# Four weight parts, another queue for the queries and another order of splits at the begin of cross attention

### Which function is being tuned?

```python
q = _split_heads(query @ Wq + bq, b)      # query = layernorm(x): 128 x 512
k = _split_heads(key @ Wk + bk, b)        # key = value = ctx: 2048 x 512
v = _split_heads(value @ Wv + bv, b)
logits = jnp.einsum('bhqd,bhkd->bhqk', q, k) / jnp.sqrt(DEPTH)
logits = jnp.where(key_padding_mask, logits, -inf)
out = jnp.einsum('bhqk,bhkd->bhqd', jax.nn.softmax(logits), v)
x = x + out @ Wo + bo
```

### What does the change do?

The weights of keys and values are split in three parts each (group 0, group 1, groups 2 and 3) where there were two (group 0, groups 1 to 3). The low parts of the last two are subtracted by GpSimd. SyncE, not GpSimd, ships the first queries, behind the first half of the keys; the weights of the queries come in two halves. In the list, the splits of value block 1 and key block 2 go ahead of halves of context block 3, and the first two turns of head 0 go ahead of the loop over heads.

```diff
@@ cross_order
-    yield "weight", 2, 0
+    yield "weight", 3, 0
...
     yield "queries", 0, 0
+    yield from project("v", 0, 1)
+    yield "k_half", 0, 2
+    yield "k", 0, 2
     yield "context", 3, 0
-    yield "v_half", 0, 1
-    yield "v", 0, 1
+    yield from split("k", 0, 2)
+    yield "k_half", 0, 3
     yield "context", 3, 1
-    yield from split("v", 0, 1)
-    yield from project("k", 0, 2)
-    yield from project("k", 0, 3)
+    yield "v_half", 0, 2
+    yield "k", 0, 3
+    yield from split("k", 0, 3)
+    yield "v", 0, 2
     yield "weight", 1, 0
     yield "score", 0, 0
     yield "score", 0, 1
-    yield from project("v", 0, 2)
+    yield from split("v", 0, 2)
+    yield "v_half", 0, 3
+    yield "v", 0, 3
+    yield "weight", 2, 0
     yield "score", 0, 2
     yield "score", 0, 3
     yield "peak", 0, 0
-    yield from project("v", 0, 3)
-    yield "weight", 3, 0
+    yield "k_half", 1, 0
+    yield from split("v", 0, 3)
     yield "lanes", 0, 0
+    yield "weight", 4, 0
     yield "score", 1, 0
     yield "score", 1, 1
-    yield "k_half", 1, 0
+    yield "turn", 0, 0
     yield "k", 1, 0
+    yield "weight", 5, 0
     yield "score", 1, 2
+    yield "turn", 0, 1
+    yield "low", 0, 0
     yield "score", 1, 3
...
-            yield "turn", h, k
-            if h or k:
+            if h or k > 1:
+                yield "turn", h, k
+            if h or k > 1:
                 yield "low", h - (k == 0), (k - 1) % KC
@@ cross_attention
-    SPLITS = (("wk", 0, 1), ("wk", 1, G), ("wv", 0, 1), ("wv", 1, G))
+    SPLITS = (("wk", 0, 1), ("wk", 1, 2), ("wk", 2, G), ("wv", 0, 1), ("wv", 1, 2), ("wv", 2, G))
+    BY_POOL = (2, 5)
+    RAW_ENDS = {0: (0, 3), 1: (4,), 2: (1, 5)}
...
+            def load_queries(a):
+                cols = slice(D // 2 * a, D // 2 * (a + 1))
+                sp.dma_start(wqo[:, :, cols], t["wq"][:, :, cols]).then_inc(wq_in[a], 16)
...
             load_context(1)
-            sp.dma_start(wqo[:], t["wq"]).then_inc(wq_in, 16)
+            load_queries(0)
             load_context(2)
             load_context(3)
             load_weight(1)
@@ SyncE, behind the 12 transfers of keys of group 0, half k
                         if k == 0:
-                            load_weight(3)
+                            sp.wait_ge(q_lo, 1)
+                            ship_queries(nc.sync, 0)
+                            load_weight(2)
+                            load_weight(4)
                         else:
+                            load_weight(5)
+                            load_queries(1)
@@ GpSimd
                 elif kind == "queries":
                     if a == 0:
-                        pool.wait_ge(q_lo, a + 1)
-                        ship_queries(nc.gpsimd, a)
...
+                elif kind == "weight" and a in BY_POOL:
+                    raw, hi, lo = part(a)
+                    pool.wait_ge(w_hi[a], 1)
+                    nc.gpsimd.tensor_tensor(lo, raw, hi, ALU.subtract).then_inc(w_lo[a], 1)
...
                 elif kind == "low":
                     if low_by(a, k) == "pool":
                         pool.wait_ge(*s.drained("turn", a, k))
+                        if (a, k) == (0, 0):
+                            pool.wait_ge(w_lo[2], 1)
@@ ScalarE, ahead of a turn's exponentials
-                    if a == 0 and k == 0:
-                        for w in w_lo:
-                            act.wait_ge(w, 1)
+                    if a == 0 and k in RAW_ENDS:
+                        for i in RAW_ENDS[k]:
+                            act.wait_ge(w_lo[i], 1)
@@ VectorE
-                if kind == "weight":
+                if kind == "weight" and a not in BY_POOL:
```

More of the change, by code:

```diff
@@ L499, in cross_attention @@
         ctx_in, ctx_hi, ctx_lo = [sem(f"ctx_in{i}") for i in range(2 * KC)], sem("ctx_hi"), sem("ctx_lo")
-        wq_in, wo_in, norm_ready = sem("wq_in"), sem("wo_in"), sem("norm_ready")
+        wq_in, wo_in, norm_ready = [sem(f"wq_in{a}") for a in range(2)], sem("wo_in"), sem("norm_ready")
         q_hi, q_lo, q_in = sem("q_hi"), sem("q_lo"), [[sem(f"q_in{a}_{i}") for i in range(HG)] for a in range(2)]
@@ L545, in load_context @@
                     sp.dma_start(staged(kc, half), ctx_dram[kc, :, DC // 2 * half:DC // 2 * (half + 1)]).then_inc(ctx_in[2 * kc + half], 16)
+            def load_queries(a):
+                cols = slice(D // 2 * a, D // 2 * (a + 1))
+                sp.dma_start(wqo[:, :, cols], t["wq"][:, :, cols]).then_inc(wq_in[a], 16)
             load_weight(0)
             load_context(0)
-            load_weight(2)
+            load_weight(3)
             sp.dma_start(x, x_dram).then_inc(x_in, 16)
@@ L694, in _ @@
                         pe.wait_ge(*s.drained("latents", 0, 0))
-                        pe.wait_ge(wq_in, 16)
+                    pe.wait_ge(wq_in[a], 16)
                     for gl in range(2):
@@ L702, in _ @@
                     out = psum["P"][s.bank("k", a, k)] if half else bank("k", a, k)
-                    if a < 2 and k == 0 and not half:
+                    if a < G - 1 and k == 0 and not half:
                         pe.wait_ge(w_lo[a], 1)
@@ L714, in _ @@
                     out = psum["P"][s.bank("v", a, k)] if half else bank("v", a, k)
-                    if a < 2 and k == 0 and not half:
-                        pe.wait_ge(w_lo[2 + a], 1)
+                    if a < G - 1 and k == 0 and not half:
+                        pe.wait_ge(w_lo[3 + a], 1)
                     for i in range(BLOCK // P // 2 * half, BLOCK // P // 2 * (half + 1)):
```

### What does the profiler show before the change?

One profiled execution on the slowest core, in us unless ns is written; L12 is line 12 of the kernel. 1 busy time (PEld: TensorE's weight loads), 2 busy tenths in 40 slices (PEclk: granted clock), 3 DMA queues, 4 the chain that ended last, 5 costly groups with the idle time before them and its releaser, 6 DMA issues.

```text
span 366.6 us, 7438 instructions; the slowest of 8 cores (359.3 to 366.6 us)
## 1 busy us (share of the span) xinstructions
PE 334.3 (91%) x2972; PEld 231.4 (63%) x2994; DVE 237.6 (65%) x400; ACT 200.7 (55%) x309; POOL 182.3 (50%) x118
## 2 busy tenths in 40 slices
PE   8795779999999998886899989999999997997993
PEld 8572735896697587664696744654555554555982
DVE  0754675565666667856304469656988999677753
ACT  2543246766767775786143332752776776673600
POOL 6217005554565654544126800980499999765001
PEclk9998889999999999968588999999999999999997
DMA  6999331310330034998299999997999999920000
GB/s 151 288 289 204 93 71 45 89 45 17 79 96 9 22 96 116 198 255 259 88 277 338 341 338 341 342 311 232 291 337 333 343 348 333 358 106 1 3 2 29
DMA packets 17220, 68.89 MB, mean 188 GB/s; under 512 B 4684, under 2 KB 4876, under 8 KB 10786
## 3 DMA queue, kind: packets, MB, share of 16 engines
q1 hardware_dynamic: 16658, 68.13, 60.9%
q0 software_dynamic: 528, 0.28, 0.3%
HBM read 61.37 MB, written 0.26 MB: 168 GB/s over the span
## 4 chain that ended last, share of the span: by engine, by line
PE 36%; DVE 6%; POOL 4%; issue 2%; ACT 2%; DVEq 0%
PE ma_psV L244 6%; PE sa_bank L244 4%; POOL halves L216 4%; DVE halves L216 3%; PE ma_psY L53 3%; PE ma_psY L54 2%; PE ma_psY L55 2%; PE ma_quad L264 2%; PE ff_bank L244 2%; PE ma_psV L54 2%; PE ma_psV L55 2%; PE ma_psV L53 2%; PE ff_bank L53 2%; PE ff_bank L54 1%; PE ff_bank L55 1%
## 5 line engine op out<-in xcount | busy, mean ns | idle before, releaser
L630 POOL TENSOR_TENSOR xa_pT<-xa_probs,xa_pT 128x512 bf16<-128x512 f32 x55 | 64.2, 1168 | 71.2 <-ACT xa_pT L771 71.2
L216 POOL TENSOR_TENSOR halves<-raw,halves 128x2048 bf16<-128x2048 f32 x13 | 63.5, 4895 | 32.5 <-ACT halves L204 32.5
L204 ACT CAST halves<-raw 128x2048 bf16<-128x2048 f32 x25 | 47.5, 1903 | 16.9 <-PE ma_psV L55 9.5
L817 DVE TENSOR_REDUCE xa_row_max<-xa_psS 128x1 f32<-128x512 f32 x64 | 43.0, 687 | 20.1 <-PE xa_psS L656 20.1
L769 ACT ACTIVATE xa_probs<-xa_psT 128x512 f32<-128x512 f32 x64 | 38.0, 597 | 29.9 <-PE xa_psT L668 28.8
L53 PE MATMUL xa_psP<-halves,context 128*128 128x128 bf16 x256 | 45.9, 223 | 0.0
L54 PE MATMUL xa_psP<-halves,context 128*128 128x128 bf16 x256 | 45.7, 223 | 0.0
L55 PE MATMUL xa_psP<-halves,context 128*128 128x128 bf16 x256 | 45.7, 223 | 0.0
L216 POOL TENSOR_TENSOR halves<-context,halves 128x2048 bf16<-128x2048 f32 x7 | 34.1, 4889 | 22.2 <-DVE ma_pT L1284 18.0
L771 ACT ACTIVATE xa_pT<-xa_psT 128x512 bf16<-128x512 f32 x60 | 35.6, 593 | 0.0
L216 DVE TENSOR_TENSOR halves<-raw,halves 128x2048 bf16<-128x2048 f32 x12 | 32.4, 2702 | 1.6 <-ACT halves L204 1.6
(11 more groups left out here) (252 smaller groups left out, 751.6 us busy)
## 6 DMA issues: line engine op xcount, KB each, us to landing
raw<-in_stream SPq DMA_DIRECT2D x32, 1024.0 KB, 15.4
context<-in_stream SPq DMA_DIRECT2D x16, 1024.0 KB, 15.9
xa_k_lanes<-xa_k_hi SPq DMA_DIRECT2D x64, 64.0 KB, 2.0
xa_k_lanes<-in_ctx SPq DMA_DIRECT2D x4, 512.0 KB, 9.6
xa_v_parts<-in_ctx SPq DMA_DIRECT2D x4, 512.0 KB, 16.6
xa_k_lanes<-xa_k_lo SPq DMA_DIRECT2D x32, 64.0 KB, 2.0
xa_wqo<-in_xattn_wq SPq DMA_DIRECT2D x1, 1024.0 KB, 13.4
xa_wqo<-in_xattn_wo SPq DMA_DIRECT2D x1, 1024.0 KB, 7.3
```

The lines of the kernel that those rows point to most:

```text
L204: (self.nc.scalar.copy(hi, raw) if by == "act" else self.nc.gpsimd.tensor_scalar(hi, raw, 1.0, None, ALU.mult)).then_inc(self.high_done, 1)
L216: engine.tensor_tensor(lo, self.raw[i % self.slots], hi, ALU.subtract).then_inc(self.low_done[by], 1)
L630: nc.gpsimd.tensor_tensor(block_of(1, k), probs[:, k, :], block_of(0, k), ALU.subtract).then_inc(s.sem_low["pool"], 1)
L817: nc.vector.tensor_reduce(row_max[:, a % 2, k:k + 1], src, AX.X, ALU.max).then_inc(s.sem_drained["S", "dve"], 1)
```

### What were the times without the change?

| What | Value |
|---|---|
| median of 3 runs (lowest, highest) | 368.8 us (367.85, 389.45) |
| profiled execution, its own time | 368.41 us |
| its span on the slowest core (range of all cores) | 366.6 us (359.3 to 366.6) |
| TensorE busy, share of the span | 334.3 us, 91% |
| VectorE, ScalarE, GpSimd busy | 237.6, 200.7, 182.3 us |
| low part of a turn on GpSimd (128x512, L630), mean | 1168 ns |
| granted TensorE clock, 28.3 to 32, 32 to 34, 41.5 to 44, 53 to 55 us | 0.95, 0.50, 0.58, 0.50 |
| TensorE busy 62 to 80, 80 to 110, 110 to 140 us | 18.00, 29.83, 28.96 us |

### Did it help?

New time over old: 1.0212, so slower.

| What | Before | Changed |
|---|---|---|
| median (runs) | 368.56 us (6) | 376.22 us (6) |
| ratio to before, 95% interval | 1 | 1.0212 [1.0175, 1.0248] |
| profiled execution, span of its slowest core | 368.41, 366.6 us | 375.99, 374.2 us |
| TensorE busy | 334.3 us, 91% | 335.0 us, 90% |
| third score of head 0 starts, slowest core (mean of 8) | 41.5 us (41.0) | 50.3 us (48.6) |

The ratio is taken from the runs in which no die of the chip was slowed. The slowest core of both profiles is core 6; views without a core's name are of it. The key and value weights now come in six parts, three each, where there were four; "the last part" is that of the value weights for groups 2 and 3 (512 KB). TensorE does the same work, 0.7 us apart in busy time, so nearly all of the 7.6 us between the spans is waiting.

What follows compares the result with a forecast made beforehand. TensorE was taken to set the time, through the start of the first value product: about 57.5 us against 59.02, a gain of 1.5 us with little lost later. Forecast 367.2 us, range 363.5 to 370.5.

Steps and rivals of the forecast that it cites:

- First wait: TensorE's 3.73 us wait for the split of value block 1: key block 3 at about 31.4 us, not 32.0; gain 0.6 us.
- SyncE's time: Shipping the queries, 8.4 us, ends near 41 us on SyncE; the keys' second half starts there, not at 37.80 us.
- The wait for these keys: TensorE's 2.10 us wait for the second half of the keys stays; the last value block gives 2.7 us of products ahead.
- The turns and the last weight part: First turn some 5 us sooner; last weight part issued near 47.5 us, landing near 53; first value product about 57.5 us.
- everything later should shift with the first value product: TensorE is near 100% busy from about 57 to 140 us, so of the 1.5 us gain little is lost later.
- Half clock: TensorE runs some 3 us at half clock after each wait; in the slower case it follows the delayed keys, 371 us.
- The way to the other side: Longer SyncE queue delays keys and last weight by 3 us more, half clock follows, 371 us; over 2% slower: chance 0.04.

### Why was the prediction wrong?

The prediction was 367.2 us, 1.4 us under the kernel before; measured were 376.22 us, a ratio of 1.0212 [1.0175, 1.0248]. The main cause is the place of the weight loads in SyncE's queue (its order of issues): with the queries moved there, 768 KB of weights came right ahead of the second half of the first keys, and the last 512 KB right behind them. TensorE's wait for those keys, ahead of the third score of head 0, grew from 2.10 to 7.90 us on the slowest core, and as a mean of the cores the first value product started 4.5 us later.

- First wait: forecast, key block 3 starts at 31.4 us instead of 32.0. Measured 32.20 us. The chain behind the wait was sized rightly (3.0 us forecast, 3.06 measured), but key block 2 ended at 29.1 us and not at 28.3. Small, and it didn't matter.
- SyncE's time: forecast, the queries take it from 32 to near 41 us, and the keys' second half starts there. Measured 32.17 and 41.55 us: near enough. The 8.4 us that it took for the queries alone were misread, as the rows give 8.7 (84.77 to 93.49 us).
- The wait for these keys: forecast that it stays about as it was, as the last value block fills the time. This is the step that failed. The block did fill 2.98 us (2.7 forecast), but the step took the keys' time from issue to landing as unchanged. The last transfer that the third score needs took 2.0 us to land before and 7.4 us after. With the two loads put ahead of the queries instead, and the keys issued at 41.26 us, almost as in the changed kernel, the keys landed in time for a wait of 1.57 us. On the kernel before, one load of 768 KB moved just ahead of these keys took the wait from 2.7 to 4.7 us as a mean of the cores and the kernel to 1.0104 [1.006, 1.0148].
- The turns and the last weight part: forecast, the first turn comes 5 us sooner and the chain of the last part ends in a first value product at 57.5 us. The first turn came at 54.63 us, 2.2 us later than before (52.44), since the late keys stand ahead of it. The chain was seen rightly but mis-sized: 512 KB took 9.0 us to land, not 5.5, and were issued 1.6 us later than forecast. The 5.5 us lay between two loads of 3.6 and 7.2 us, though the same view of the kernel before had loads of 512 KB at 9.6 us and of 256 KB at 9.5. It is the second cause, hidden behind the first: with the weights ahead of the queries TensorE waited 4.16 us for it on the same core, and the kernel still took 372.94 us, a ratio of 1.0172 [1.0089, 1.0255]. With the queries back on GpSimd as well and the last part issued with the others, no core waited for it, the first value product started 2.5 us sooner than before the change, and the kernel took 368.57 us, a ratio of 1.0055 [1.002, 1.0091], well under the changed kernel's interval.
- That everything later should shift with the first value product, with little lost later, failed as well. 4.5 us at the first value product became 7.6 us at the end. 2.2 of them are lost by the last value product, where five cores, against one before, stand still for 1.4 to 3.4 us without a releaser while the next layer's 4 MB arrive. With that load held back until the last turn no core had the gap, and the stretch from the first to the last value product fell from 116.4 to 113.9 us. As a mean the gaps make up 1.4 of the 2.2 us. How many cores meet them changed from run to run, between one and five of eight with the load in place.
- Half clock, which the prediction feared, is no part of the loss at the begin: up to its first value product TensorE was busy for 23.3 us before and 23.7 us after.
- The way to the other side was named (a longer SyncE queue, keys and last weight 3 us later, 371 us). Its direction came true, but it left out the bytes ahead of the keys and was priced too low: 371 us is less than 2% above the kernel before and just outside the prediction's own range, so the 4% given to over 2% slower wasn't for it.

The Trainium skill, page "DMA: Bandwidth & Descriptors", section "Queues, rings and completion order", says that SyncE owns one ring on each of the 16 DMA engines and that on each of them descriptors are consumed in ring order. By that rule small transfers stand on each DMA engine behind the large ones issued before them from the same engine; the trace agrees in that the last needed key transfer took 7.4 us to land behind the loads and 2.0 without them. It doesn't tell waiting in a ring from sharing the DMA engines: the first key transfer landed near 47.2 us, ahead of both loads (near 48.0 and 49.6 us).

Open: whether another engine's queue for the loads would have spared the keys; 0.8 of the 2.2 us up to the last value product and the 0.9 us behind it; and how the 7.7 us in the timed runs split between the causes, as the intervals of the single repairs overlap. A kernel with both the last part early and the next layer's load held back was not run, so it isn't shown whether the new order could win.

### What carries over to other kernels?

Moving transfers to another engine's queue moves everything behind them, so list the queue anew, with bytes: a transfer that a critical wait hangs on arrives at its issue plus its time to land, and that time grows with the bytes issued shortly ahead of it. Issue large loads that are needed late behind small ones that are needed soon, but check as well whose in-order item waits for the last of them. When two late arrivals run side by side, repairing one shows the other, so an experiment on one of them can move the time little and still be right.

### What did the runs show of the hardware?

- TensorE stood still for 1.4 to 4.1 us, with nothing in the profile that held it, while a 4 MB load kept the DMA busy (a share of 93% or more in 17 of the 18 gaps of all profiles, 75% in one); with the load gone from that stretch (DMA at 6%) it didn't. All these gaps stand ahead of a turn near the end of cross attention. In nine of the ten gaps of 2.4 us or more a transfer of the profile's instruction queue falls inside the gap, in none of the eight shorter ones. This points to the engine's own instructions arriving late; that it was this transfer which TensorE waited for is inferred.
- The Trainium skill, page "Runtime: NRT & Kernel Launch", section "Instruction fetch mechanics", says that an engine fetches its next block of instructions through a DMA queue of its own, and that crossing a block is mostly hidden. The gap of 3.4 us under a full DMA, and its absence without the load, fit the first; as to the second, if the gaps are such crossings, they were not hidden here.
- A transfer of 64 KB between two on-chip tiles took 2.0 us from issue to landing, and 7.4 us when 768 KB of loads had been issued in the 2.3 us ahead of it.
- A load of 512 KB took 9.0 us from issue to landing in the changed kernel, more than the 7.2 us that 768 KB took in the kernel before; with the other weights issued ahead of the queries the same 512 KB took 6.3 us.
